# Softmax cores of a three-stage block: two ScalarE steps moved, and the output bias as one bf16 product

## Chip, cores and metric

One core of a Trainium2 chip. The time is device microseconds from the start to the end of one launch of the whole program. Three runs of the kernel before are known, and one profiled execution.

## What is computed

The input is 16 batches of 256 tokens with 128 channels. Three stages follow each other, each on `x + ...`: a feed-forward block, a linear attention, and the feed-forward block again with the same weights. The feed-forward block holds a causal softmax attention with 16 heads of 8 channels and an output bias, and a mixture of 8 experts of which each token takes 2:

```python
def attention(x, wq, wk, wv, wo, bo):
    ...
    attn = jax.nn.softmax(scores / np.sqrt(HEAD_DIM), axis=-1)
    ctx = jnp.einsum('bhqk,bkhd->bqhd', attn, v).reshape(b, t, EMB)
    return ctx @ wo + bo
def _L0_ffn_ref(...):
    h = layernorm(x, ln1_scale, ln1_shift)
    x = x + attention(h, wq, wk, wv, wo, bo)
    h = layernorm(x, ln2_scale, ln2_shift)
    x = x + moe_ff(h, gate_w, w1, w2, w3)
    return x
x = x + 0.5 * _L0_ffn_ref(_layernorm(x), ...)
x = x + _L0_attn_ref(_layernorm(x), ...)
x = x + 0.5 * _L0_ffn_ref(_layernorm(x), ...)
```

## The kernel before, in words

The program is written engine by engine: each of TensorE, ScalarE, VectorE, GpSimd and SyncE has a list of its own, in the order in which the code issues it, and waits on semaphores. Nothing reorders a list, so an instruction that waits holds back all that stands behind it on its engine.

The phases are numbered 0 (softmax), 1 (linear), 2 (softmax). A softmax phase has a front (projections of all 16 batches, through device memory), then the **core**, a loop over the batches `b`, then the experts. In the core an iteration has four steps `g`, of four heads each. One step of the core goes like this:

- TensorE, `natural` (lines 449 and 453): scores of step g+1, for the row maxima. VectorE, `maxima_far` and `maxima_near` (1083, 1092), takes their negative maxima.
- TensorE, `turned` (468, 472, 475): the transposed scores of step g with mask and maximum added. It waits until the exponential before has emptied its banks.
- ScalarE, `exps` (771): the exponential of 128x1536 into `pf`; then `p_high` (788): its fp16 part `p_hi`. VectorE, `p_low` (1100): the rest, `p_lo`.
- TensorE, `values` (516): both parts times the values, into `bank_pv`; ScalarE, `pv_read` (795), reads that after two steps.

Between these steps stand the links of a chain that belongs to earlier batches, and that goes through all engines: `denominators` on VectorE (1157) and the quotient `cx` on GpSimd (1547, 1551); `back_turn` (TensorE, 377) transposes it, `ctx_turned` (ScalarE, 801) copies it, `back_wo` (383 bias, 386 product) projects it; `back_y` (VectorE, 1169) adds, `back_stats` and `back_aggr` (1178 to 1186) take mean and variance; `back_rstd` (GpSimd, 1559 to 1562) takes the inverse root; **`n2_norm`** (ScalarE, 823) normalises; `back_h2` (TensorE, 412) transposes, `h2_turned` (ScalarE, 835) copies, `back_gate` (TensorE, 418) multiplies by the gate weights; **`gates_out`** (ScalarE, 852) copies the 128x16 gates; `choose_top` (VectorE, 1204) and what follows picks the two experts, and GpSimd scatters the tokens (1516). `keep_n2` (830) and `y_hat` (815) are two more copies on ScalarE. All transposes and products of this chain use one PSUM bank, `mx`, in turn: each fill waits until the one before has been read out, so `back_turn` of batch b-1 waits for `gates_out` of batch b-2.

In iteration b ScalarE does `n2_norm` and `gates_out` for batch b-2, and `ctx_turned` and `y_hat` for batch b-1. The first two iterations have none of the first kind. Iterations 4 to 15 are a loop on ScalarE; the last three batches' remains are finished behind the core. The bias was added by a float32 product of the identity with `bo_b`, a tile that has the bias in each row:

```python
if ph["soft"]:
    nc.tensor.matmul(mx[:, 0:T * P], ident[:, :], bo_b[:, :].unsqueeze(1).to_broadcast([P, T, P]), ...)
```

Of the kernel before, what the change touches and what calls it, by code (L numbers as in the profile page):

```python
# [13 lines left out]
BF16 = mybir.dt.bfloat16  # L14
U32 = mybir.dt.uint32
I32 = mybir.dt.int32
ALU = mybir.AluOpType
# [3 lines left out]
P = 128  # L21
B = 16
T = 2
# [51 lines left out]
def build(nc, x, Wq, Wk, Wv, Wo, ln1_s, ln1_b, wq, wk, wv, wo, bo, ln2_s, ln2_b, gate_w, w1, w2, w3, out):  # L75
    ctx = ExitStack()

    def sb(name, shape, dt=F32):
        return ctx.enter_context(nc.sbuf_tensor(name, shape, dt))

    with ctx:
# [27 lines left out]
        ones = sb("ones", [P, P], BF16)  # L109
# [5 lines left out]
        w_o = [sb(f"w_o{n}", [P, P]) for n in range(2)]  # L115
        ln = sb("ln", [P, 4])
        bo_b = sb("bo_b", [P, P])
        gw = sb("gw", [P, E])
        w12 = sb("w12", [P, E, 2, 2, HID], F16)
        w3s = sb("w3s", [P, 2, E, HC, P], F16)  # L120
# [90 lines left out]
        mx = mx_bank  # L211
# [11 lines left out]
        def sems(n, names):  # L223
# [1 line left out]


        shared = sems("all", "xn_in hi_in v_hi ht_in v_done qk_done v_out turn_done cx_in pv_out "
                             "turned exped p_hi_in p_lo_in pv_done")
        both = "filled emptied stats rstd cv_back cp_front qk_out "
        of_soft = both + "y_in scored negm_in stats2 rstd2 n2_in cp_back x_in "  # L230
        of_soft += "cv_route n2_kept top_in chosen_in ranked cp_slot scattered num_in rden_in"
        of_linear = both + "neg_in exp_in full_in k_turn_done k_nat_in state_done state_in carry_done carry_in"
        phases = [dict(shared, n=n, soft=soft, w=0 if soft else 1, back_links=1 if soft else 4,
                       **sems(n, of_soft if soft else of_linear)) for n, soft in enumerate((True, False, True))]
# [57 lines left out]
        def _(pe):  # L292
            def fill(ph, b, name):

                if not (isinstance(b, int) and b == 0 and name == "b1"):
                    pe.wait_ge(ph["emptied"], fill_no(ph, b, name))
# [82 lines left out]

            def back_wo(ph, b):  # L380
                fill(ph, b, "b3")
                if ph["soft"]:
                    nc.tensor.matmul(mx[:, 0:T * P], ident[:, :], bo_b[:, :].unsqueeze(1).to_broadcast([P, T, P]),
                                     start=True, stop=False, skip_group_check=True)
                for t in range(T):
                    ins = nc.tensor.matmul(mx[:, t * P:(t + 1) * P], cxt[:, t * P:(t + 1) * P], w_o[ph["w"]][:, :],
                                           start=(t == 0 and not ph["soft"]), stop=True, skip_group_check=True)
                ins.then_inc(ph["filled"], 1)
# [6 lines left out]
                ins.then_inc(last_ctx, 1)  # L395

            def last_bias():
                nc.tensor.matmul(psum[1][:, 0:T * P], ident[:, :], bo_b[:, :].unsqueeze(1).to_broadcast([P, T, P]),
                                 start=True, stop=False, skip_group_check=True)

            def last_wo(ph):
# [255 lines left out]
        def _(sc):  # L657
# [197 lines left out]
            def iteration(ph, b, place=4, turn=0):  # L855
                for g in range(S):
                    if ph["soft"] and g == 2 and place > 1:
                        h2_turned(ph, b - 2)
                    if ph["soft"] and g == 3 and place > 1:
                        gates_out(ph, b - 2)  # L860
                    if ph["soft"] and g == 3 and place > 0:
                        ctx_turned(ph, b - 1)
                    if g:
                        p_high(ph, b, g - 1)
                    elif place > 0:
                        p_high(ph, b - 1, S - 1)
                    exps(ph, b, g, (turn + g) % 3)
                    if ph["soft"] and g == 1 and place > 1:
                        n2_norm(ph, b - 2)
                    if g == 1 and place > 0:  # L870
                        pv_read(ph, b - 1, 1)
                    if ph["soft"] and g == 2 and place > 1:
                        keep_n2(ph, b - 2)
                    if ph["soft"] and g == 2 and place > 0:
                        y_hat(ph, b - 1)
                    if g == 3:
                        pv_read(ph, b, 0)
                    if not ph["soft"] and g == 3 and place > 0:
                        ctx_turned(ph, b - 1)
# [81 lines left out]
        def _(ve):  # L961
# [147 lines left out]
            def back_context(ph, b):  # L1109

                c = Chain(ve, ph["cv_back"], b * ph["back_links"])
                ve.wait_ge(ph["pv_out"], ph["n"] * (2 * B) + 2 * b + 2)
                if ph["soft"]:
                    nc.vector.tensor_tensor(num[:, :, :, :], pv_sb[:, :, :, 0:HD], pv_sb[:, :, :, HD + 1:VC], ALU.add)\
                        .then_inc(ph["num_in"], 1)
                    nc.vector.reciprocal(rden[:, :, :], pv_sb[:, :, :, HD]).then_inc(ph["rden_in"], 1)
                    ve.wait_ge(ph["num_in"], b + 1)
                    ve.wait_ge(ph["rden_in"], b + 1)
                else:
                    c.link(nc.vector.tensor_scalar(rden[:, :, :], pv_sb[:, :, :, HD], 1e-6, None, ALU.max))  # L1120
                    nc.vector.tensor_tensor(num[:, :, :, :], pv_sb[:, :, :, 0:HD], pv_sb[:, :, :, HD + 1:VC], ALU.add)
                    c.link(nc.vector.reciprocal(rden[:, :, :], rden[:, :, :]))
                nc.vector.tensor_tensor(cx[:, :, :].rearrange("p t (h d) -> p t h d", h=H), num[:, :, :, :],
                                        rden[:, :, :].unsqueeze(3).to_broadcast([P, T, H, HD]), ALU.mult)\
                    .then_inc(ph["cx_in"], 1)
# [328 lines left out]
        def _(gp):  # L1454
# [15 lines left out]
            def core_constants():  # L1470
# [23 lines left out]
                nc.gpsimd.iota(iota_e[:, :], pattern=[[1, E]], base=0, channel_multiplier=0,  # L1494
                               allow_small_or_imprecise_dtypes=True).then_inc(consts, 1)

            def slots(ph, b):

                c = Chain(gp, ph["cp_slot"], b * 5)
                gp.wait_ge(ph["ranked"], b + 1)  # L1500
                c.link(nc.gpsimd.tensor_tensor(at_slot[:, :, :, :], onehot2[:, b, :, :, :],
                                               pos[:, b, :, :].unsqueeze(2).to_broadcast([P, T, 2, E]), ALU.mult))
                for w in (4, 2, 1):
                    c.link(nc.gpsimd.tensor_tensor(at_slot[:, :, :, 0:w], at_slot[:, :, :, 0:w],
                                                   at_slot[:, :, :, w:2 * w], ALU.add))
                nc.gpsimd.tensor_copy(slot[:, T * b:T * (b + 1), :], at_slot[:, :, :, 0]).then_inc(ph["cp_slot"], 1)
# [34 lines left out]
            def back_context(ph, b):  # L1541

                gp.wait_ge(ph["pv_out"], ph["n"] * (2 * B) + 2 * b + 2)
                if b:
# [1 line left out]
                    gp.wait_ge(ph["filled"], fill_no(ph, b - 1, "b1") + 1)  # L1546
                nc.gpsimd.tensor_tensor(num[:, :, :, :], pv_sb[:, :, :, 0:HD], pv_sb[:, :, :, HD + 1:VC], ALU.add)\  # L1547
                    .then_inc(ph["num_in"], 1)
                gp.wait_ge(ph["num_in"], b + 1)
                gp.wait_ge(ph["rden_in"], b + 1)  # L1550
                nc.gpsimd.tensor_tensor(cx[:, :, :].rearrange("p t (h d) -> p t h d", h=H), num[:, :, :, :],
                                        rden[:, :, :].unsqueeze(3).to_broadcast([P, T, H, HD]), ALU.mult)\
                    .then_inc(ph["cx_in"], 1)
# [36 lines left out]
            def attention(ph):  # L1590
# [8 lines left out]
                if ph is phases[0]:  # L1599
# [5 lines left out]
                    nc.gpsimd.iota(iota_h[:, :], pattern=[[P, 2]], base=0, channel_multiplier=1,  # L1605
                                   allow_small_or_imprecise_dtypes=True).then_inc(consts, 1)
                    gp.wait_ge(w_in, weights_in)
                if ph["soft"]:
                    for b in range(B):
                        iteration(ph, b, place=b)  # L1610
# [175 lines left out]
```

## Time and profile before

| | us |
|---|---|
| three runs | 1265.7, 1273.05, 1269.52 (median 1269.52) |
| the profiled execution: its own time | 1268.13 |
| its span | 1266.4 |
| TensorE busy | 1005.4 (79%) |
| VectorE busy | 1004.3 (79%) |
| ScalarE busy | 809.9 (64%) |
| GpSimd busy | 606.8 (48%) |
| core of phase 0, first to last exponential | 69 to 344 |
| core of phase 2, the same | 804 to 1079 |

Busy time counts the stretches in which at least one instruction of an engine runs. The time before an instruction in which its engine stood idle is shown in brackets in a timeline, with what ended it. Rows of one engine overlap by some hundredths where the next instruction starts while the last one drains. The line numbers are those of the kernel before; in the changed kernel ScalarE's lines stand 4 higher.

### The profile page before, as it was taken

Reading aid. Unit: us, or ns where it says so; the run is one execution under the profiler, and the core shown is the slowest. Engines: PE = TensorE matmul, PEld = TensorE weight load, DVE = VectorE, ACT = ScalarE, POOL = GpSimd, SP = SyncE. Lnnn points to the kernel's source line nnn. Section 1 sums busy time; section 2 is a strip of 40 time slices with the busy share of each in tenths; the row PEclk is TensorE's granted clock in tenths of the full one; section 3 lists DMA queues with packets and bytes.
Section 4 is the critical chain, followed back from the end, with each engine's and each line's share of the span. In section 5 each row is a group of like instructions: output and inputs, shape, how many; then the busy total and the mean of one; then the engine's idle time right before and its main releaser. Section 6 shows DMA issues by size and latency. Waiting matters only on the chain.

```text
span 1266.4 us, 33806 instructions
## 1 busy us (share of the span) xinstructions
PE 1005.4 (79%) x11644; PEld 738.5 (58%) x11644; DVE 1004.3 (79%) x2199; ACT 809.9 (64%) x1282; POOL 606.8 (48%) x862
## 2 busy tenths in 40 slices
PE   2799999999829997476798967899999998389970
PEld 2577677677616665355455545677677776266650
DVE  5689999999867886775678775899999998578875
ACT  2679888888715555455555546688888888255550
POOL 4303677666754666210033340026777767646660
PEclk9989999999959999777878879999999999699995
DMA  3673233335112332343112104311111110123326
GB/s 108 220 238 108 90 115 116 116 95 173 32 42 79 90 88 60 121 135 103 60 52 68 56 12 157 95 36 50 50 46 40 42 52 15 41 79 89 88 63 204
DMA packets 146340, 111.58 MB, mean 88 GB/s; under 512 B 15664, under 2 KB 140848, under 8 KB 146224
## 3 DMA queue, kind: packets, MB, share of 16 engines
q1 hardware_dynamic: 124080, 78.70, 21.3%
q0 software_dynamic: 9088, 18.76, 4.5%
q10 hardware_dynamic: 13056, 12.59, 2.8%
q8 instruction: 71, 1.16, 0.4%
q14 instruction: 45, 0.37, 0.1%
HBM read 43.49 MB, written 59.82 MB: 82 GB/s over the span
## 4 chain that ended last, share of the span: by engine, by line
PE 36%; ACT 20%; DVE 17%; issue 14%; POOL 7%; DMA 3%; ACTq 2%; SPq 0%; POOLq 0%; DVEq 0%
PE banks L468 5%; PE banks L475 5%; POOL ys L1584 4%; PE bank_pv L516 4%; ACT p_hi L788 4%; PE banks L472 3%; PE banks L453 3%; ACT pf L771 3%; DVE p_lo L1403 3%; ACT pf L926 3%; DVE pf L1410 2%; DVE x_all L1046 2%; PE banks L449 2%; ACT n L823 2%; PE banks L488 2%
## 5 line engine op out<-in xcount | busy, mean ns | idle before, releaser
L771 ACT ACTIVATE pf<-banks 128x1536 f32<-128x1536 f32 x128 | 185.8, 1452 | 76.6 <-PE banks L475 69.0
L1100 DVE TENSOR_TENSOR p_lo<-pf,p_hi 128x1536 f16<-128x1536 f32 x128 | 223.5, 1746 | 9.9 <-ACT p_hi L788 8.6
L1584 POOL DMA_INDIRECT ys<-y_out,dest x156 | 149.8, 960 | 117.7 <-ACT y_out L932 92.7
L1516 POOL DMA_INDIRECT xs<-n_all,slot x128 | 174.6, 1364 | 54.5 <-issue 37.5
L788 ACT CAST p_hi<-pf 128x1536 f16<-128x1536 f32 x128 | 188.6, 1474 | 2.0
L475 PEld LDWEIGHTS banks<-ident,negm 128*128 128x128 f16 x1536 | 119.4, 98 | 79.2 <-issue 3.8
L1083 DVE TENSOR_REDUCE negm<-banks 128x4 f16<-128x1024 f32 x128 | 153.8, 1202 | 7.9 <-PE banks L453 7.6
L468 PE MATMUL banks<-qst,kst 96*128 96x512 f16 x384 | 148.3, 386 | 2.6 <-ACT pf L771 2.6
L475 PE MATMUL banks<-ident,negm 128*128 128x128 f16 x1536 | 149.8, 220 | 0.0
L453 PE MATMUL banks<-kst,qst 96*128 96x128 f16 x1536 | 128.5, 219 | 0.0
L453 PEld LDWEIGHTS banks<-kst,qst 96*128 96x128 f16 x1536 | 108.1, 98 | 31.5 <-issue 0.8
L610 PE MATMUL banks<-p_hi,w 128*128 128x256 f16 x624 | 120.0, 280 | 3.5 <-DVE p_lo L1396 3.5
L516 PE MATMUL bank_pv<-v_hl,p_hi 128*128 128x17 f16 x1792 | 110.4, 171 | 4.2 <-DVE p_lo L1100 3.4
L516 PE MATMUL bank_pv<-v_hl,p_lo 128*128 128x17 f16 x1792 | 109.9, 170 | 0.0
L516 PEld LDWEIGHTS bank_pv<-v_hl,p_hi 128*128 128x128 f16 x1792 | 104.3, 96 | 7.2 <-DVE p_lo L1100 4.2
L449 PE MATMUL banks<-maskb,identb 128*128 128x512 bf16 x256 | 97.8, 382 | 4.7 <-DVE p_lo L1000 2.9
L1525 POOL TENSOR_SCALAR rs<-mv 128x2 f32<-128x2 f32 (+4 forms) x27 | 6.2, 229 | 195.8 <-DVE mv L1146 121.1
L516 PEld LDWEIGHTS bank_pv<-v_hl,p_lo 128*128 128x128 f16 x1792 | 98.4, 96 | 1.9
L472 PE MATMUL banks<-maskt,identb 128*128 128x512 bf16 x256 | 98.5, 385 | 0.0
L920 ACT CAST p_hi<-pf 128x256 f16<-128x256 f32 x78 | 31.6, 405 | 87.0 <-DVE pf L1410 87.0
L1547 POOL TENSOR_TENSOR num<-pv_sb 128x256 f32<-128x256 f32 x30 | 20.0, 665 | 140.0 <-ACT pv_sb L795 139.8
L610 PE MATMUL banks<-p_lo,w 128*128 128x256 f16 x312 | 87.0, 279 | 0.0
(217 smaller groups left out, 2558.6 us busy)
## 6 DMA issues: line engine op xcount, KB each, us to landing
xs<-zeros SPq DMA_DIRECT2D x128, 130.0 KB
qk_d<-p_hi ACTq DMA_DIRECT2D x48, 256.0 KB, 2.1
x_nats<-xs SPq DMA_DIRECT2D x78, 130.0 KB
qst<-qk_d SPq DMA_DIRECT2D x192, 48.0 KB
kst<-qk_d SPq DMA_DIRECT2D x48, 192.0 KB
pf<-ys SPq DMA_DIRECT2D x32, 256.0 KB, 3.1
v_hl<-v_all SPq DMA_DIRECT2D x48, 136.0 KB
qk_d<-p_lo SPq DMA_DIRECT2D x96, 64.0 KB, 1.7
```

Source lines behind the costliest of these rows:

```text
L453: ins = nc.tensor.matmul(banks_n[:, c, j * P:(j + 1) * P], qst[0:KR, place[0], g, j, tq * P:(tq + 1) * P], kst[0:KR, place[0], g, tk * P:( ...
L468: ins = nc.tensor.matmul(banks_t[:, c, :], kst[0:KR, place[0], g, tk * P:(tk + 1) * P], qst[0:KR, place[0], g, :, tq * P:(tq + 1) * P], st ...
L472: nc.tensor.matmul(banks_t[:, c, :], identb[:, :], maskt[:, :, :].rearrange("p a b -> p (a b)"), start=False, stop=False, skip_group_check ...
L475: ins = nc.tensor.matmul(banks_t[:, c, j * P:(j + 1) * P], negm[:, g % 2, tq, j:j + 1].to_broadcast([P, P]), ident16[:, :], start=False, s ...
L516: ins = nc.tensor.matmul(bank_pv[:, o:o + VC], src[:, c, j, :], v_hl[:, place[0], tk, h, :], start=(i == 0 and ph["soft"]), stop=(i == len ...
L610: ins = nc.tensor.matmul(psum[2 * (t % 2) + w][:, hc * TS:(hc + 1) * TS], w12[:, bass.ds(e, 1), w, pw, hc * P:(hc + 1) * P] .rearrange("p ...
L771: nc.scalar.activation(pf[:, g % 2, :, :, :].rearrange(flat), banks_t[:, :, :].rearrange("p a b -> p (a b)"), ACT.Exp, scale=HD ** -0.5).t ...
L788: nc.scalar.copy(p_hi[:, g % 2, :, :, :].rearrange(flat), pf[:, g % 2, :, :, :].rearrange(flat))\
L1083: nc.vector.tensor_reduce(negm[:, g % 2, 1, :], banks_n[:, 1:3, :].rearrange("p c (h k) -> p h c k", h=GH), AX.XY, ALU.max, negate=True).t ...
L1100: nc.vector.tensor_tensor(lo, pf[:, g % 2, :, :, :].rearrange(flat), hi, ALU.subtract)\
L1516: nc.gpsimd.indirect_dma_start(xs, bass.IndirectOffsetOnAxis(ap=slot[:, T * b + t, k:k + 1], axis=0), n2_all[:, T * b + t, :], None).then_ ...
L1584: nc.gpsimd.indirect_dma_start(ys, bass.IndirectOffsetOnAxis(ap=dest[:, t % YB, h:h + 1], axis=0), y_out[:, t % YB, h, :], None).then_inc( ...
```

## The change

Four things are changed.

1. In the ScalarE loop of a softmax core, `n2_norm` of step 1 stands ahead of the exponential of that step, and no longer behind it.
2. `gates_out` leaves the beginning of step 3 and stands right behind the exponential of step 2, ahead of `keep_n2` and `y_hat`.
3. The bias product: GpSimd splits `bo_b` once, at the start, into three bf16 parts that lie in rows 0, 32 and 64 of a tile that is zero elsewhere. TensorE multiplies a bf16 matrix of ones by that tile, in one product in place of the float32 one. It waits once for the parts (`consts`, 4).
4. Two semaphores of the softmax phases are shared between them, with another count to wait for.

```diff
+            def bias_rows():
+                c.link(nc.gpsimd.memset(bo_rows[:, :], 0.0))
+                for n, row in enumerate((0, 32, 64)):
+                    c.link(nc.gpsimd.tensor_copy(bo_part[:, :], bo_b[:, :]))
+                    ins = nc.gpsimd.tensor_copy(bo_rows[row:row + 1, :], bo_part[row:row + 1, :])
+                    c.link(ins)
+                    if n < 2:
+                        c.link(nc.gpsimd.tensor_tensor(bo_b[:, :], bo_b[:, :], bo_part[:, :], ALU.subtract))
+                gp.sem_inc(consts, 1)
...
             def back_wo(ph, b):
                 fill(ph, b, "b3")
+                if ph is phases[0] and isinstance(b, int) and b == 0:
+                    pe.wait_ge(consts, 4)
                 if ph["soft"]:
-                    nc.tensor.matmul(mx[:, 0:T * P], ident[:, :], bo_b[:, :].unsqueeze(1).to_broadcast([P, T, P]),
+                    nc.tensor.matmul(mx[:, 0:T * P], ones[:, :], bo_rows[:, :].unsqueeze(1).to_broadcast([P, T, P]),
...
                     if ph["soft"] and g == 2 and place > 1:
                         h2_turned(ph, b - 2)
-                    if ph["soft"] and g == 3 and place > 1:
-                        gates_out(ph, b - 2)
                     if ph["soft"] and g == 3 and place > 0:
                         ctx_turned(ph, b - 1)
...
-                    exps(ph, b, g, (turn + g) % 3)
                     if ph["soft"] and g == 1 and place > 1:
                         n2_norm(ph, b - 2)
+                    exps(ph, b, g, (turn + g) % 3)
                     if g == 1 and place > 0:
                         pv_read(ph, b - 1, 1)
                     if ph["soft"] and g == 2 and place > 1:
+                        gates_out(ph, b - 2)
                         keep_n2(ph, b - 2)
...
-                    ve.wait_ge(ph["num_in"], b + 1)
-                    ve.wait_ge(ph["rden_in"], b + 1)
+                    ve.wait_ge(ph["num_in"], ph["n"] // 2 * B + b + 1)
+                    ve.wait_ge(ph["rden_in"], ph["n"] // 2 * B + b + 1)
```

ScalarE's list, in the body of the loop over batches 4 to 15, from the fp16 part of step 0 to that of step 2 (`n` is the normalised token, `gates` the gate values, `n_all` what is kept for the scatter). Before:

```order
L788 CAST p_hi<-pf 128x1536
L766 REGISTER_ALU
L771 ACTIVATE pf<-banks 128x1536
L823 ACTIVATE n<-y,rs 128x128 x2
L795 COPY pv_sb<-bank_pv 128x2x136
...
L771 ACTIVATE pf<-banks 128x1536
L830 ISA
L830 COPY n_all<-n 128x2x128
L812 REGISTER_ALU
...
L849 REGISTER_ALU
L852 COPY gates<-bank_mx 128x16
L800 REGISTER_ALU
L801 COPY cxt<-bank_mx 128x256
```

The same place in the changed kernel:

```order
L792 CAST p_hi<-pf 128x1536
L827 ACTIVATE n<-y,rs 128x128 x2
L770 REGISTER_ALU
L775 ACTIVATE pf<-banks 128x1536
L799 COPY pv_sb<-bank_pv 128x2x136
...
L775 ACTIVATE pf<-banks 128x1536
L853 REGISTER_ALU
L856 COPY gates<-bank_mx 128x16
L834 ISA
L834 COPY n_all<-n 128x2x128
...
L804 REGISTER_ALU
L805 COPY cxt<-bank_mx 128x256
```

The normalisation has passed one exponential, and the copy of the gates has passed the three copies of `keep_n2` and `y_hat`; nothing else changed places on ScalarE. TensorE's list at the end of step 3, before:

```order
L383 MATMUL bank_mx<-bo_b,ident 128x256
L386 MATMUL bank_mx<-w_o,cxt 128x128 x2
L448 ISA
L449 MATMUL banks<-maskb,identb 128x512
```

and in the changed kernel:

```order
L387 MATMUL bank_mx<-bo_rows,ones 128x256
L390 MATMUL bank_mx<-w_o,cxt 128x128 x2
L452 ISA
L453 MATMUL banks<-maskb,identb 128x512
```

The bias product stands where it stood, with other operands.

## Rows read from the trace of the kernel before

**Rows 1.** Windows: length, then PE, PEld, DVE, ACT, POOL busy, PEclk, DMA share, GB/s

```profile
202.12:219.70 17.58, 16.35 (x239) 12.52 (x238) 16.19 (x32) 14.65 (x19) 12.17 (x16) 1.00 0.35 107
```

**Rows 2.** Waits from 100 to 340 us: total, times, longest

```profile
DVE top L1204 <- ACT gates L852: 11.8, 14, 0.8
...
PE bank_mx L377 <- ACT gates L852: 9.6, 14, 1.8
PE bank_mx L412 <- ACT n L823: 8.9, 14, 0.7
```

**Rows 3.** Timeline of VectorE, one iteration: start, length, [idle before, releaser]

```profile
205.19 0.14 DVE L1186 BATCH_NORM_AGGREGATE mv<-st 128x2 f32<-128x6 f32 x1
205.25 1.72 DVE L1100 TENSOR_TENSOR p_lo<-pf,p_hi 128x1536 f16<-128x1536 f32 x1
...
211.18 0.35 DVE L1157 RECIPROCAL rden<-pv_sb 128x32 f32<-128x32 f32 x1 [0.32 <-ACT pv_sb L795]
...
213.43 1.76 DVE L1100 TENSOR_TENSOR p_lo<-pf,p_hi 128x1536 f16<-128x1536 f32 x1 [0.23 <-ACT p_hi L788]
216.03 0.17 DVE L1204 MAX8 top<-gates 128x8 f32<-128x8 f32 x1 [0.84 <-ACT gates L852]
...
218.46 1.75 DVE L1100 TENSOR_TENSOR p_lo<-pf,p_hi 128x1536 f16<-128x1536 f32 x1
```

**Rows 4.** Timeline of ScalarE, the same iteration

```profile
208.66 1.45 ACT L771 ACTIVATE pf<-banks 128x1536 f32<-128x1536 f32 x1 [0.60 <-PE banks L475]
210.01 0.87 ACT L823 ACTIVATE n<-y,rs 128x128 f32<-128x128 f32 x2
210.78 0.37 ACT L795 COPY pv_sb<-bank_pv 128x272 f32<-128x272 f32 x1
211.48 0.56 ACT L835 ACTIVATE h2t<-bank_mx,ln 128x256 f32<-128x256 f32 x1 [0.33 <-PE bank_mx L412]
...
213.30 1.45 ACT L771 ACTIVATE pf<-banks 128x1536 f32<-128x1536 f32 x1
...
215.72 0.16 ACT L852 COPY gates<-bank_mx 128x16 f32<-128x16 f32 x1
...
216.68 1.48 ACT L788 CAST p_hi<-pf 128x1536 f16<-128x1536 f32 x1
```

**Rows 5.** Timeline of TensorE, the same iteration

```profile
211.00 0.43 PE L412 MATMUL bank_mx<-ident,n 128*128 128x128 f32 x2 [0.66 <-ACT n L823]
211.28 0.38 PE L468 MATMUL banks<-qst,kst 96*128 96x512 f16 x1
211.50 0.38 PE L472 MATMUL banks<-maskt,identb 128*128 128x512 bf16 x1
...
213.64 0.59 PE L418 MATMUL bank_mx<-gw,h2t 128*128 128x8 f32 x4
...
215.93 0.44 PE L377 MATMUL bank_mx<-ident,cx 128*128 128x128 f32 x2 [0.57 <-ACT gates L852]
...
218.58 0.68 PE L383 MATMUL bank_mx<-bo_b,ident 128*128 128x256 f32 x2
219.10 0.61 PE L386 MATMUL bank_mx<-w_o,cxt 128*128 128x128 f32 x4
```

**Rows 6.** Timeline of GpSimd, the same iteration, then three rows of other places

```profile
205.53 1.53 POOL L1559 TENSOR_SCALAR rs<-mv 128x2 f32<-128x2 f32 x1 [2.03 <-DVE mv L1186]
...
208.13 0.20 POOL L1562 TENSOR_TENSOR rs<-rs 128x2 f32<-128x2 f32 x1
...
99.00 0.23 POOL L1559 TENSOR_SCALAR rs<-mv 128x2 f32<-128x2 f32 x1 [8.79 <-DVE mv L1186]
...
1066.43 2.92 POOL L1516 DMA_INDIRECT xs<-n_all,slot  x1 [0.56 <-issue]
...
88.83 0.67 POOL L1547 TENSOR_TENSOR num<-pv_sb 128x256 f32<-128x256 f32 x1 [43.99 <-ACT pv_sb L795]
```

**Rows 7.** Windows, columns as in the first group: in the last iteration of phase 0

```profile
339.00:341.00 2.00, 1.95 (x11) 1.21 (x11) 0.95 (x9) 1.50 (x2) 1.60 (x2) 0.60 0.10 33
```

More of the change, by code:

```diff
@@ L117, in build @@
         bo_b = sb("bo_b", [P, P])
+        bo_part = sb("bo_part", [P, P], BF16)
+        bo_rows = sb("bo_rows", [P, P], BF16)
         gw = sb("gw", [P, E])
@@ L227, in build @@
         shared = sems("all", "xn_in hi_in v_hi ht_in v_done qk_done v_out turn_done cx_in pv_out "
-                             "turned exped p_hi_in p_lo_in pv_done")
+                             "turned exped p_hi_in p_lo_in pv_done num_in rden_in")
         both = "filled emptied stats rstd cv_back cp_front qk_out "
         of_soft = both + "y_in scored negm_in stats2 rstd2 n2_in cp_back x_in "
-        of_soft += "cv_route n2_kept top_in chosen_in ranked cp_slot scattered num_in rden_in"
+        of_soft += "cv_route n2_kept top_in chosen_in ranked cp_slot scattered"
         of_linear = both + "neg_in exp_in full_in k_turn_done k_nat_in state_done state_in carry_done carry_in"
@@ L397, in last_bias @@
             def last_bias():
-                nc.tensor.matmul(psum[1][:, 0:T * P], ident[:, :], bo_b[:, :].unsqueeze(1).to_broadcast([P, T, P]),
+                nc.tensor.matmul(psum[1][:, 0:T * P], ones[:, :], bo_rows[:, :].unsqueeze(1).to_broadcast([P, T, P]),
                                  start=True, stop=False, skip_group_check=True)
@@ L1548, in back_context @@
                     .then_inc(ph["num_in"], 1)
-                gp.wait_ge(ph["num_in"], b + 1)
-                gp.wait_ge(ph["rden_in"], b + 1)
+                gp.wait_ge(ph["num_in"], ph["n"] // 2 * B + b + 1)
+                gp.wait_ge(ph["rden_in"], ph["n"] // 2 * B + b + 1)
                 nc.gpsimd.tensor_tensor(cx[:, :, :].rearrange("p t (h d) -> p t h d", h=H), num[:, :, :, :],
@@ L1607, in attention @@
                     gp.wait_ge(w_in, weights_in)
+                    bias_rows()
                 if ph["soft"]:
```

## The prediction

> **What bounds the kernel now.** I read the windows first, then the waits of one softmax core, then the timelines of one iteration, engine by engine. Almost every iteration of the two cores looks like the one from 202.12 to 219.70 us: 17.58 us, in which TensorE is busy for 16.35, VectorE for 16.19 and ScalarE for 14.65, at a granted clock of 1.00, TensorE's upper level of 2.4 GHz [rows 1]. So VectorE and TensorE are both nearly full, and what is left to gain is their waits. The waits of phase 0's core say what they wait for: VectorE for the gates, 14 times; TensorE for the gates, 14 times, and for the normalised `n`, 14 times [rows 2]. In the timeline the reader is to see that VectorE stands 0.32 us ahead of the reciprocal, 0.23 ahead of the second `p_lo` and 0.84 ahead of `top`: 1.39 us, just what its busy time leaves of the iteration [rows 3]. TensorE stands 0.66 us ahead of the transpose of `n` and 0.57 ahead of the transpose of `cx` [rows 5].
>
> The cause is ScalarE's order. GpSimd has the inverse root ready at 208.33 [rows 6], but ScalarE first runs an exponential from 208.66 and begins `n` at 210.01; and the gates, ready on TensorE at 214.23 [rows 5], are copied at 215.72, behind two other steps [rows 4].
>
> **The change, part by part.** I move one iteration forward, with durations and distances of the rows.
>
> *`n2_norm` ahead of the exponential.* It can begin at about 208.43: the end on GpSimd and 0.1 us for the signal, between the 0.03 that the reciprocal takes behind `pv_sb` and the 0.20 that GpSimd takes behind the variance [rows 3, 4, 6]. What stands behind `n` begins 0.77 us after it (210.01 to 210.78), so the exponential begins at 209.20, **0.54 late**: it had waited 0.60 us for TensorE anyway, and now waits for GpSimd instead [rows 4]. It ends at 210.65. `pv_read` follows 1.35 after its beginning and ends at 210.92, 0.23 earlier than now, since `n` no longer stands between; of VectorE's 0.32 some 0.09 is left. TensorE has `n` when it comes to the transpose at 210.34, loses nothing there, and then waits for the late exponential until some 0.05 past 210.65. So the scores of step 2 begin at 210.70 and not at 211.28, **0.58 earlier** [rows 5]. The second `p_lo` waited for its fp16 part, which was ready 2.65 behind the beginning of `pv_read` (210.78 to 213.43); in these lay 0.33 of ScalarE's wait for the transpose of `n`, which now comes in time [rows 4]. So the fp16 part is ready at 210.55 + 2.65 - 0.33 = 212.87, and VectorE comes to the `p_lo` at 213.43 - 0.23 - 0.23 = 212.97: its wait of 0.23 goes, by a margin of 0.1.
>
> *`gates_out` behind the exponential of step 2.* TensorE has the gates 0.58 earlier, at 213.65. The exponential begins at 212.70, as its scores come 0.58 earlier too (13.30 less that is 12.72), and 1.35 later, at 214.05, ScalarE is free for the copy: the gates are there 0.40 before. The copy ends at 214.21. VectorE comes to `top` at 216.03 - 0.84 - 0.46 = 214.73: its wait of 0.84 goes. TensorE comes to the transpose of `cx` at 215.93 - 0.57 - 0.58 = 214.78: its wait of 0.57 goes. Queued behind the new wait for the gates are `keep_n2`, `y_hat`, `ctx_turned` and the fp16 part of step 2; that part comes 1.15 earlier with the transpose, at 215.53 for 216.68, and ends at 217.01. VectorE comes to it at 218.46 - 1.30 = 217.16 [rows 3]. It is just in time, and the next thing that would be late.
>
> *The bias product.* Two passes of float32 take 0.52 us, from 218.58 to 219.10; a bf16 product of 512 columns passes in 0.22 (211.28 to 211.50 to the next) [rows 5], so 256 columns take 0.11 (an estimate). TensorE gains 0.41 a batch. Alone that is worth nothing, as VectorE is the fuller engine once the waits are gone; but it takes TensorE's share of an iteration from 16.35 to 15.94, below VectorE's. Without it TensorE would stop the gain at 17.58 - 0.66 - 0.57 = 16.35, which is 1.23.
>
> *The sum of one iteration.* VectorE gets back 0.23 + 0.23 + 0.84 = 1.30. Its rows overlap by some 0.08 where it waits for nothing (the `p_lo` at 205.25 begins before the variance ends at 205.33 [rows 3]), which each removed wait may give back too, up to 0.24 in all; the fp16 part that ends at 217.01 caps this at about 1.4. I take **1.35**. The lower bound is 0.84 + 0.08, when only the wait for the gates goes; the upper is 1.39 + 0.24 = 1.63. The iterations of the first kind are 14 in each core, 28 in all [rows 2]: 28 x 1.35 = **37.8 us**, with 26 and 45.6 at the ends.
>
> *Small terms.* In the last iteration TensorE waits 1.8 us for the gates [rows 2], having no scores of a next batch, and runs the scores behind that at a granted clock of 0.60, part of it at the lower level of 1.2 GHz [rows 7]. There more goes: between 0 and 3 us per core, which GpSimd's scatters behind it partly hold back. I take 1 in all. Building the bias rows costs GpSimd nine small operations, each between the 0.20 of the smallest row and the 0.67 of a 128x256 sum: 2 to 6 us, inside the 43.99 us that it waits for its first context [rows 6]; without that cover it would cost those 2 to 6 us once. TensorE's one new wait stands behind that first context. The shared semaphores cost nothing: the same waits with other counts.
>
> Against the profiled execution's own 1268.1 us (span 1266.4 and 1.7 around it) that gives 1268.1 - 38.8 = 1229.3. It lies 1.4 below the median of the runs shown, 1269.5, so I say **1230 us**.
>
> **Row and rule at one place.** The first instruction of the inverse root takes 1.53 us beside a `p_lo` that runs from 205.25, and 0.23 where VectorE runs none at its start; so 1.3 us of the time to the inverse root is GpSimd standing beside VectorE [rows 3, 6]. That stretch was off ScalarE's path and is now on it. I keep it as the row has it, since the chain of four still lies between the same two `p_lo`s: it ends at 208.33, and the next `p_lo` ends at 210.86 and so begins near 209.1.
>
> The Trainium skill (GPSIMD Engine Reference, Specifications) says that GpSimd shares its interfaces to SBUF with VectorE and contends with instructions that read two inputs there; this trace agrees, 1.53 against 0.23 us. By that rule alone any of the four could be held, and the sum would then be that of the third rival.
>
> **The rivals.**
>
> 1. *Only the gates pay.* The exponential that is 0.54 late could pass its delay on to the second `p_lo` and to the reciprocal. For it: the fp16 part is ready at 212.87 against 212.97, a margin of 0.1. Against: ScalarE no longer has `n` between that exponential and what follows. Then 0.92 a batch is left, 26 us: about 1242.
> 2. *The delay isn't made up at all.* If the 0.54 also passes on to the gates, 0.84 - 0.54 = 0.30 a batch is left: 1260. Against: the scores of step 2 follow `n` as well as the exponential, and both come earlier.
> 3. *GpSimd is held twice.* If the shift lays a second instruction of the inverse root beside the next `p_lo`, 1.3 us more comes onto ScalarE's path: 1.35 - 1.3 is nothing, about 1267. Against: both ends hang on the same variance, and 0.8 lies between.
> 4. *Slower: GpSimd comes late.* ScalarE now stands at its wait for the inverse root with an exponential queued behind it. If GpSimd is still in its scatters when the variance is there, each further us is a us of the iteration. It has 2.03 us to spare there now, some 0.7 after the gain [rows 6]. It loses from 0.7 + 1.35 = 2.05 us of added scatter time a batch on. The longest scatter takes 2.92 [rows 6]; if that much is added in each batch, the root is 2.22 late, 0.87 more than the gain: 28 x 0.87 = 24 us slower, 1292. Against: it takes a whole scatter, or two stretched ones, in each batch.
> 5. *More than forecast.* All overlaps come back and the last iterations gain 3 us each: 1268.1 - 45.6 - 6 = 1217.
>
> That the change doesn't do what it says is excluded by the printed order, which has both steps where the diff puts them.
>
> **How the numbers follow.** The forecast's own range is 1219 to 1238 (1.05 to 1.63 a batch, with the small terms): 0.64. The first rival with its surroundings, 1238 to 1252: 0.18. The second 0.05, the third 0.06, the fourth 0.03, the fifth beyond 1219: 0.04. The range that holds 8 of 10 reaches from 1219 to 1252. A measurement of this kernel can tell about 0.5% from no change, 6.3 us. Faster by more than that: forecast, first, second (at 1260 it is 0.7%) and fifth, 0.91. Within it: the third, 0.06. Slower: the fourth, 0.03.
>
> **What would show it.** Right: iterations of 16.1 to 16.4 us from one variance to the next; `top` without a wait for the gates; TensorE's transposes of `n` and `cx` without a wait for ScalarE; the exponential of step 1 beginning 0.8 us behind `n`; the bias product at 0.11 us; VectorE idle for 0.1 to 0.3 us an iteration. Wrong, step by step: `p_lo` of step 1 or 2 waiting longer than 0.2 us for `p_hi` (rivals 1 and 2), the inverse root taking over 3.1 us behind the variance (rival 3), GpSimd starting it later than 0.2 us behind the variance (rival 4). The forecast as a whole is wrong if iterations stay above 16.8 us.

## The result and the profile after

The changed kernel takes 1224.05 us (median of 4 runs, 1222.91 to 1226.4) against 1268.75 us for the kernel before: 0.9648 of its time, with a 95% interval from 0.9615 to 0.968. In the profiled executions the span falls from 1266.4 to 1221.7 us. From the first to the last variance, phase 0's core falls from 255.27 to 232.86 us and phase 2's from 254.85 to 232.66: 22.41 + 22.19 = 44.6 of the 44.7 us lie there. An iteration, from one variance to the next, takes 16.06 us (median) for 17.61; some take up to 16.27, and the first three of phase 0 16.34 to 16.40.

One ordinary iteration of phase 0, in the view of windows (columns as in [rows 1]):

```profile
162.96:179.00 16.04, 15.68 (x244) 12.03 (x241) 16.02 (x32) 14.48 (x19) 12.20 (x15) 1.00 0.40 118
```

VectorE is busy for 16.02 of 16.04 us; before, it was 16.19 of 17.58. Its timeline, to be read beside [rows 3]:

```profile
162.96 0.15 DVE L1189 BATCH_NORM_AGGREGATE mv<-st 128x2 f32<-128x6 f32 x1
163.03 1.72 DVE L1103 TENSOR_TENSOR p_lo<-pf,p_hi 128x1536 f16<-128x1536 f32 x1
...
166.89 1.75 DVE L1103 TENSOR_TENSOR p_lo<-pf,p_hi 128x1536 f16<-128x1536 f32 x1
168.65 0.35 DVE L1160 RECIPROCAL rden<-pv_sb 128x32 f32<-128x32 f32 x1
...
170.59 1.75 DVE L1103 TENSOR_TENSOR p_lo<-pf,p_hi 128x1536 f16<-128x1536 f32 x1
172.26 0.16 DVE L1207 MAX8 top<-gates 128x8 f32<-128x8 f32 x1
...
174.71 1.76 DVE L1103 TENSOR_TENSOR p_lo<-pf,p_hi 128x1536 f16<-128x1536 f32 x1
```

All three brackets of [rows 3] are gone: no wait ahead of the reciprocal, the second `p_lo` or `top`. ScalarE's timeline, beside [rows 4]:

```profile
166.14 0.88 ACT L827 ACTIVATE n<-y,rs 128x128 f32<-128x128 f32 x2 [0.51 <-POOL rs L1576]
166.92 1.43 ACT L775 ACTIVATE pf<-banks 128x1536 f32<-128x1536 f32 x1
168.25 0.37 ACT L799 COPY pv_sb<-bank_pv 128x272 f32<-128x272 f32 x1
168.52 0.57 ACT L839 ACTIVATE h2t<-bank_mx,ln 128x256 f32<-128x256 f32 x1
...
170.45 1.45 ACT L775 ACTIVATE pf<-banks 128x1536 f32<-128x1536 f32 x1
171.80 0.17 ACT L856 COPY gates<-bank_mx 128x16 f32<-128x16 f32 x1
...
173.19 1.48 ACT L792 CAST p_hi<-pf 128x1536 f16<-128x1536 f32 x1
```

The normalisation now waits 0.51 us for GpSimd's root, and the gates are copied right behind the exponential without a wait. Two places are just in time: `pv_sb` ends at 168.62 and its reader begins at 168.65; the fp16 part ends at 174.67 and its reader begins at 174.71. TensorE and GpSimd, beside [rows 5, 6]:

```profile
167.74 0.39 PE L416 MATMUL bank_mx<-ident,n 128*128 128x128 f32 x2
168.49 0.38 PE L472 MATMUL banks<-qst,kst 96*128 96x512 f16 x1 [0.36 <-ACT pf L775]
...
172.41 0.39 PE L379 MATMUL bank_mx<-ident,cx 128*128 128x128 f32 x2
...
175.01 0.27 PE L387 MATMUL bank_mx<-bo_rows,ones 128*128 128x256 bf16 x1
175.12 0.61 PE L390 MATMUL bank_mx<-w_o,cxt 128*128 128x128 f32 x4
```

```profile
163.31 1.53 POOL L1573 TENSOR_SCALAR rs<-mv 128x2 f32<-128x2 f32 x1 [0.77 <-DVE mv L1189]
...
165.91 0.20 POOL L1576 TENSOR_TENSOR rs<-rs 128x2 f32<-128x2 f32 x1
```

TensorE's two waits of [rows 5] are gone, one of 0.36 for the late exponential has come, and the bias product is followed by the next 0.11 us behind its begin. The last iteration of a core gains more, 17.39 to 14.70 us in phase 0 and 17.36 to 14.83 in phase 2. A window of 6 us in phase 0's, around TensorE's wait for the gates, first before, then after (not the same work):

```profile
334.20:340.20 6.00, 4.21 (x53) 3.03 (x53) 4.64 (x13) 5.15 (x10) 4.86 (x8) 0.93 0.00 0
```

```profile
316.00:322.00 6.00, 4.26 (x76) 3.40 (x76) 4.74 (x15) 6.00 (x10) 4.83 (x7) 1.00 0.04 12
```

TensorE's long wait for the gates there, 1.8 us in [rows 2], is 0.66 now. Over the whole of this iteration the granted clock is 1.00, where it was 0.90.

### The profile page after: what moved, and what is told of

It reads as the page before. It is cut to its first block, busy times and chain, and to the rows that moved or that the text cites. A ratio compares the mean times of both kernels' runs of the same rounds, so it can differ in the third digit from the quotient of the medians.

```text
span 1221.7 us, 33752 instructions
## 1 busy us (share of the span) xinstructions
PE 985.2 (81%) x11612; PEld 726.5 (59%) x11612; DVE 1000.7 (82%) x2199; ACT 804.4 (66%) x1282; POOL 605.2 (50%) x871
## 4 chain that ended last, share of the span: by engine, by line
PE 29%; DVE 21%; issue 17%; POOL 14%; ACT 14%; DMA 3%; ACTq 1%; DVEq 1%; SPq 0%; POOLq 0%
POOL ys L1598 4%; PE banks L472 4%; ACT pf L775 4%; PE bank_pv L520 3%; PE banks L479 3%; POOL rs L1573 3%; DVE p_lo L1406 3%; ACT pf L929 3%; DVE pf L1413 2%; PE banks L476 2%; PE banks L457 2%; DVE x_all L1049 2%; PE banks L492 2%; PE banks L495 2%; POOL xs L1530 2%
## 5 line engine op out<-in xcount | busy, mean ns | idle before, releaser
L1095 DVE TENSOR_REDUCE negm<-banks 128x4 f16<-128x512 f32 x128 | 86.2, 673 | 0.0
```

## The experiments

All ratios are to the kernel before, timed on the same chip (1265.82 to 1267.55 us beside the experiments, 1268.75 beside the change); "iteration" is the median from one variance to the next.

**The parts, one by one.** Each kernel is the kernel before with the named part alone, or with both moves and the float32 bias. The edits are those parts of the diff that stands ahead of the prediction; the kernel with the bias alone also has the shared semaphores:

```diff
# normalisation alone
+                    n2_norm(ph, b - 2)
                     exps(ph, b, g, (turn + g) % 3)
# gates alone
                     exps(ph, b, g, (turn + g) % 3)
+                    gates_out(ph, b - 2)
                     keep_n2(ph, b - 2)
# bias alone
-                    nc.tensor.matmul(mx[:, 0:T * P], ident[:, :], bo_b[:, :].unsqueeze(1).to_broadcast([P, T, P]),
+                    nc.tensor.matmul(mx[:, 0:T * P], ones[:, :], bo_rows[:, :].unsqueeze(1).to_broadcast([P, T, P]),
```

Normalisation alone:

> Only the normalisation is moved ahead of the exponential; the copy of the gates and the float32 bias stay as before. Loop theory (the iteration of before was as long as the round from TensorE through ScalarE back to TensorE, so each part takes off what it takes off that round): the scores of step 2 come 0.58 us earlier, an iteration takes 17.0 us, 28 x 0.58 = 16 us, about 1252. VectorE theory (the prediction's: what counts are the waits of VectorE): 0.46 comes back at the reciprocal and at the second p_lo, 13 us, about 1256, with a longer wait for the gates. Rival (the exponential that begins 0.54 late is not made up): no gain, 1268 or more.

Gates alone:

> Only the copy of the gates is moved behind the exponential of step 2; the normalisation and the float32 bias stay as before. Loop theory: TensorE's wait of 0.57 us for the gates goes, its wait of 0.66 for the normalised tokens stays, an iteration takes 17.0 us, 16 us in all, about 1253, and VectorE waits elsewhere for what it does not get. VectorE theory: its wait of 0.84 for the gates goes and 0.08 of overlap with it, 26 us, about 1243. Rival (ScalarE now stands at the gates): a wait of ScalarE ahead of the gates, no gain.

Both moves, float32 bias:

> Both moves, with the float32 bias of before. Prediction: TensorE stops the gain at 16.35 us an iteration, 1.23 x 28 = 34 us, about 1234. From the rows of the changed kernel, where TensorE is busy for 15.68 of 16.04 and stands 0.36 at an exponential: 15.68 + 0.41 = 16.1, about 1226, and TensorE no longer waits. If the bias did not matter at all: 1224.

Bias alone:

> Only the bias product is changed; both steps of ScalarE stay where they were. Prediction (alone worth nothing): 1268, an iteration stays at 17.58 us. Loop theory: the 0.41 us lies on the round from TensorE to ScalarE and back, so an iteration takes 17.17 us, 28 x 0.41 = 11.5 us, about 1257, and VectorE's wait for the gates shrinks from 0.84 to about 0.4.

| kernel | us | ratio, 95% | iteration | VectorE's waits in it |
|---|---|---|---|---|
| before | 1268.75 | 1 | 17.61 | 0.32 + 0.23 + 0.84 |
| bias alone | 1256.31 | 0.991 (0.9877 to 0.9944) | 17.18 | 0.23 + 0.82 |
| normalisation alone | 1245.91 | 0.9847 (0.9819 to 0.9875) | 16.95 | 0.82 |
| gates alone | 1243.06 | 0.982 (0.9769 to 0.9871) | 16.80 | 0.45 + 0.23 |
| both moves | 1224.04 | 0.9653 (0.9628 to 0.9679) | 16.09 | none |
| all (the change) | 1224.05 | 0.9648 (0.9615 to 0.968) | 16.06 | none |

One window each, in the order of bias, normalisation, gates, both moves:

```profile
169.84:187.02 17.18, 15.94 (x242) 12.16 (x239) 16.13 (x33) 14.65 (x19) 12.16 (x15) 1.00 0.36 110
```

```profile
163.88:180.82 16.94, 16.29 (x244) 12.42 (x241) 16.10 (x33) 14.64 (x19) 11.84 (x15) 1.00 0.36 112
```

```profile
166.76:183.56 16.80, 16.14 (x245) 12.48 (x242) 16.12 (x33) 14.45 (x18) 13.72 (x15) 1.00 0.35 113
```

```profile
164.46:180.54 16.08, 16.08 (x245) 12.37 (x242) 16.06 (x32) 14.48 (x18) 12.21 (x15) 1.00 0.38 118
```

Neither theory has all of it. The loop theory has the bias alone (17.17 for the measured 17.18) and the normalisation (17.0 for 16.95), but not the gates (17.0 for 16.80). The VectorE theory has the gates (1243 us), but expects nothing of the bias, and 0.46 of the normalisation, which gives 0.66. An iteration is the busy time and the waits of any engine, as a matter of counting; what the rows show is that VectorE's busy time stays at 16.02 to 16.19 us in all of these kernels, so that each part is worth about the waits that it takes from VectorE. The gates alone make the one at the reciprocal a little longer. The bias alone pays since the exponential of step 0 waits for TensorE, and the reciprocal's wait hangs behind that exponential. ScalarE with the bias alone, where this wait was 1.43 before, and VectorE in the same iteration, with no wait at the reciprocal:

```profile
169.37 1.45 ACT L775 ACTIVATE pf<-banks 128x1536 f32<-128x1536 f32 x1 [1.02 <-PE banks L479]
```

```profile
175.44 0.35 DVE L1161 RECIPROCAL rden<-pv_sb 128x32 f32<-128x32 f32 x1
...
177.69 1.76 DVE L1104 TENSOR_TENSOR p_lo<-pf,p_hi 128x1536 f16<-128x1536 f32 x1 [0.23 <-ACT p_hi L792]
180.27 0.17 DVE L1208 MAX8 top<-gates 128x8 f32<-128x8 f32 x1 [0.82 <-ACT gates L856]
```

**Are the parts additive?** With the normalisation moved, the bias and the move have the same wait to take away, so by that sum the bias should add nothing to it. The theory I then held, a round through TensorE and ScalarE, says the opposite. The edit is against the changed kernel, as all those that follow:

```diff
+                    if ph["soft"] and g == 3 and place > 1:
+                        gates_out(ph, b - 2)
...
-                        gates_out(ph, b - 2)
                         keep_n2(ph, b - 2)
```

> The changed kernel with the gates' copy back at its old place behind step 2's cast: the normalisation ahead of its exponential and the bf16 bias, without the third part. Round theory (the old iteration is as long as the round TensorE, ScalarE, TensorE, and each part takes its own piece out of it until VectorE is full at 16.0): 17.61 less 0.64 and 0.41 is 16.55 an iteration, some 28 x 1.05 = 29 us below the kernel before: 1238 us. Rival (VectorE's queue decides, the bias adds nothing to the normalisation): 16.95 an iteration as with the normalisation alone, 1246 us.

1247.87 us, 0.9836 (0.9801 to 0.987), iteration 16.95: the same as the normalisation alone. VectorE's one wait left is that for the gates:

```profile
174.17 0.17 DVE L1208 MAX8 top<-gates 128x8 f32<-128x8 f32 x1 [0.82 <-ACT gates L856]
```

The round theory falls, and the sum over VectorE's waits has passed a test that it could have failed. ScalarE shows why the bias is worth nothing here, with the normalisation alone and then with the bias beside it:

```profile
167.05 0.88 ACT L823 ACTIVATE n<-y,rs 128x128 f32<-128x128 f32 x2 [0.29 <-POOL rs L1562]
```

```profile
167.14 0.88 ACT L827 ACTIVATE n<-y,rs 128x128 f32<-128x128 f32 x2 [0.70 <-POOL rs L1577]
```

The exponential of step 0 comes 0.41 us earlier with the bias, and ScalarE then waits 0.41 longer for GpSimd's root, which hangs on VectorE's variance and not on TensorE.

**What bounds the changed kernel.** VectorE is full, but its reciprocal also begins right when ScalarE has copied `pv_sb`, at the end of the chain variance, root, normalisation, exponential. Four kernels ask which of the two holds it. In their expectations theory A is that VectorE alone does, theory B, the tie, that both do, and theory C that the chain alone does. The first leaves out work of VectorE, the residual add of batches 0 to 13 (those rows of the output keep their old `x`). The second makes the root late. The third puts the variance ahead of the near maxima, and the add, which stood in the next step, ahead of the variance. The fourth leaves the add out, and puts the statistics ahead of the far maxima and the variance ahead of the near ones:

```diff
# 1: the residual add left out
-                    if soft and g == 1 and place > 1:
-                        x_step(ph, b - 2)
# 2: root later
+                nc.gpsimd.tensor_tensor(late[:, :], half[:, 0:T], half[:, 0:T], ALU.pow)
                 c.link(nc.gpsimd.tensor_scalar(rs2[:, 0, :], mv2[:, :, 1], EPS, None, ALU.add))
# 3: variance earlier
+                    if soft and g == 0 and place > 1:
+                        x_step(ph, b - 2)
+                        back_aggr(ph, b - 2)
                     if ahead:
                         maxima_near(ph, *ahead)
-                    if soft and g == 0 and place > 1:
-                        back_aggr(ph, b - 2)
-                    if soft and g == 1 and place > 1:
-                        x_step(ph, b - 2)
# 4: statistics and variance earlier, the add left out
+                    if soft and g == 0 and place > 1:
+                        back_stats(ph, b - 2)
                     if ahead:
                         maxima_far(ph, *ahead)
-                    if soft and g == 0 and place > 1:
-                        back_stats(ph, b - 2)
...
+                    if soft and g == 0 and place > 1:
+                        back_aggr(ph, b - 2)
                     if ahead:
                         maxima_near(ph, *ahead)
-                    if soft and g == 0 and place > 1:
-                        back_aggr(ph, b - 2)
-                    if soft and g == 1 and place > 1:
-                        x_step(ph, b - 2)
```

> The changed kernel with VectorE's residual add (x_all<-y,x_all 128x256, L1194, 0.33 us of VectorE's time in each iteration) left out for batches 0 to 13 of both softmax cores; those rows of the output keep their old x. Theory A (VectorE alone is the bound, 16.02 of 16.04 us busy): the iteration falls by the whole 0.33 to about 15.71, TensorE's 15.7 next, and 28 iterations bring about 9 us: 1215 us. Theory B (a tie: the round from the variance over GpSimd's inverse root, ScalarE's normalisation and exponential to the row sums is as long as VectorE's queue up to the reciprocal): the reciprocal (L1160) then waits some 0.3 us for the copied row sums, the iteration stays at 16.0 and the time at about 1224 us.

1225.81 us, 0.9669 (0.9638 to 0.9701), iteration 16.05: nothing gained. VectorE's saved 0.33 us stands ahead of the reciprocal:

```profile
165.19:181.23 16.04, 15.68 (x244) 12.03 (x241) 15.68 (x31) 14.48 (x19) 12.97 (x15) 1.00 0.37 118
```

```profile
170.88 0.35 DVE L1160 RECIPROCAL rden<-pv_sb 128x32 f32<-128x32 f32 x1 [0.36 <-ACT pv_sb L799]
```

> The changed kernel with one more power of 0.72 us on GpSimd ahead of the inverse root's own, into a tile that nobody reads: ScalarE gets rs 0.7 us later in each iteration, VectorE's and TensorE's work is the same. Theory A (VectorE alone is the bound, the root has room): the iteration stays at 16.0 to 16.2, the time at 1224 to 1228 us. Theory B (tie): each iteration is longer by most of the 0.72, about 16.6 to 16.75, and the time is 1241 to 1244 us; the reciprocal of the row sums waits for ScalarE's copy.

1286.17 us, with single runs from 1279.61 to 1304.48, and 1.015 (1.0091 to 1.0209): much more than either theory. The quieter iterations take 16.97, others 18.5 to 21.3. GpSimd in one of the latter, of 19.92:

```profile
198.47 2.04 POOL L1574 TENSOR_TENSOR late<-half 128x2 f32<-128x2 f32 x1 [0.76 <-DVE mv L1190]
...
201.09 0.71 POOL L1577 TENSOR_TENSOR rs<-rs,half 128x2 f32<-128x2 f32 x1
201.87 2.00 POOL L1578 TENSOR_TENSOR rs<-rs 128x2 f32<-128x2 f32 x1
```

and VectorE beside it:

```profile
198.21 1.73 DVE L1104 TENSOR_TENSOR p_lo<-pf,p_hi 128x1536 f16<-128x1536 f32 x1
...
202.07 1.75 DVE L1104 TENSOR_TENSOR p_lo<-pf,p_hi 128x1536 f16<-128x1536 f32 x1
206.42 0.35 DVE L1161 RECIPROCAL rden<-pv_sb 128x32 f32<-128x32 f32 x1 [2.60 <-ACT pv_sb L800]
```

The root has no room, as the tie says, but the price was mis-sized. Two instructions of the root are held by a subtraction of VectorE. The added power ends at 200.51, 0.57 behind one that ends at 199.94 (a power alone takes 0.71); this hold stands in place of the one that the first instruction had. The last product takes 2.00 instead of 0.20 and ends at 203.87, after a subtraction that ends at 203.82. In a quiet iteration of the same run it escapes:

```profile
184.90 0.34 POOL L1578 TENSOR_TENSOR rs<-rs 128x2 f32<-128x2 f32 x1
```

```profile
185.11 1.75 DVE L1104 TENSOR_TENSOR p_lo<-pf,p_hi 128x1536 f16<-128x1536 f32 x1
```

It begins 0.21 us ahead of the subtraction there, and 0.20 ahead in the held one: a hundredth decides. The hold is the prediction's third rival, brought about by a root that is 0.9 us later. It costs more than its 1.8 us: VectorE's waits for the row sums and for the gates are 2.60 and 1.00 in the held iteration, 0.94 and nothing in the quiet one.

> The changed kernel with the same work in another order on VectorE: the variance's aggregation stands ahead of the near maxima (0.6 us) of its group, so GpSimd's root can begin some 0.6 us earlier against the subtractions. Theory A (VectorE alone is the bound) and theory B (tie, both must be relaxed): nothing gained, 16.0 an iteration and 1224 us. Theory C (only the round over the root is the bound, and VectorE is full by its pace): 0.3 us an iteration or more, to about 1215 us.

1222.86 us, 0.9649 (0.9618 to 0.968), iteration 16.08: nothing gained, as both theories A and B have it. GpSimd, then VectorE, show what became of the head start:

```profile
177.54 0.24 POOL L1572 TENSOR_SCALAR rs<-mv 128x2 f32<-128x2 f32 x1 [0.51 <-DVE mv L1189]
177.86 1.81 POOL L1573 TENSOR_SCALAR rs<-mv 128x2 f32<-128x2 f32 x1
```

```profile
177.26 0.66 DVE L1095 TENSOR_REDUCE negm<-banks 128x4 f16<-128x512 f32 x1
177.84 1.75 DVE L1103 TENSOR_TENSOR p_lo<-pf,p_hi 128x1536 f16<-128x1536 f32 x1
```

The first instruction runs free beside the maxima, 0.24 us; the second begins 0.02 behind the subtraction and ends 0.08 behind it. So 0.57 of head start brings the normalisation 0.29 nearer to the subtraction (begin to begin, 2.82 for 3.11). The run doesn't decide on theory C, as it has not eased the chain: from the variance to the end of `pv_sb` it takes 5.95 for 5.66 in the changed kernel (162.96 to 168.62), and VectorE's way from the reciprocal to the next variance only 0.26 less, 10.09 for 10.35, with the add now in it. What speaks against theory C is VectorE's own row in the changed kernel: of 16.04 us it has 0.02 to lose.

> The changed kernel with both relaxed: the variance ahead of the maxima of its group, and the residual add of batches 0 to 13 left out (those rows of the output keep their old x). Theory A (VectorE alone): like the run that only leaves the add out, about 15.71 an iteration and 1215 us. Theory B (tie): only this run gains, 15.7 to 15.8 an iteration, where TensorE's busy 15.7 is next, 1215 to 1217 us, while the run that only leaves the add out stays near 1224 us.

1219.55 us, 0.9626 (0.9596 to 0.9656), iteration 15.87: the only one of the four that is shorter, as the tie says, by 0.18 and not by 0.33.

```profile
160.60:176.47 15.87, 15.69 (x243) 12.04 (x241) 15.79 (x32) 14.47 (x18) 12.32 (x16) 1.00 0.39 120
```

VectorE, TensorE with a wait of 0.18 for the exponential, and the chain over the root stand within 0.2 us of each other there. So the tie of VectorE and the chain rests on the first kernel, where VectorE had room and the chain held it, and on VectorE's full row; the fourth agrees with it, for 0.2 us an iteration and some 5 us in all. The interval of its ratio overlaps that of the changed kernel; beside the third kernel, on the same chip, all its runs are shorter (1216.27 to 1220.1 against 1222.19 to 1224.78).

**A version of its own** takes that add off VectorE and keeps the output: it has the order of the fourth kernel, ScalarE halves `y`, and GpSimd adds it.

```diff
+                nc.scalar.mul(yh[:, :, :], y2[:, :, :], 0.5).then_inc(ph["half_in"], 1)
...
                         keep_n2(ph, b - 2)
+                        half_y(ph, b - 2)
...
+                nc.gpsimd.tensor_tensor(x_all[:, b, :, :], x_all[:, b, :, :], yh[:, :, :], ALU.add)
```

> A version of its own: the changed kernel with the variance ahead of the maxima of its group, and the residual add taken off VectorE for batches 0 to 13 of both softmax cores: ScalarE halves y right behind the copy of the normalised rows (a 128x256 copy, 0.37 us), GpSimd adds it one batch later between its last scatter and the numerators (0.66 us, where it now waits 0.8 for the copied row sums). Tie theory (VectorE's 0.33 and the head start of the root both count, and the two engines have room): 15.87 an iteration as in the run without the add, 1218 to 1220 us. Rival (the moved work comes back, as GpSimd and VectorE hold each other up, or GpSimd gets late): 16.0 to 16.3 an iteration, 1223 to 1231 us.

1232.74 us, 0.9728 (0.9702 to 0.9755), iteration 16.17: slower than the changed kernel. The halving stands in front of the fp16 part of step 2, and VectorE waits for that; GpSimd's sum takes 1.43, where 0.66 was expected:

```profile
191.40 1.76 DVE L1112 TENSOR_TENSOR p_lo<-pf,p_hi 128x1536 f16<-128x1536 f32 x1 [0.20 <-ACT p_hi L793]
```

```profile
184.15 1.43 POOL L1580 TENSOR_TENSOR x_all<-x_all,yh 128x256 f32<-128x256 f32 x1
```

That is not all of the loss. The profiled execution is 10.4 us longer than that of the changed kernel (1232.1 for 1221.7), and only 4.5 of it lie in the two cores; the rest, 5.1 of it between them, stays unexplained.

The next run moves the halving in front of the normalisation, where ScalarE waits for the root; the last is the changed kernel beside it.

```diff
+                        half_y(ph, b - 2)
                         n2_norm(ph, b - 2)
...
-                        half_y(ph, b - 2)
```

> The version of its own once more, with ScalarE's halving of y put ahead of the normalisation, into the time in which ScalarE waits for the inverse root, and no longer in front of the fp16 part of step 2. Theory (in the version before only that fp16 part came late, VectorE waited 0.20 us for it; VectorE's queue without the add is 15.8 to 15.9): the wait goes and the iteration is 15.87 to 15.95, 1219 to 1222 us. Rival (GpSimd's added sum, 1.43 us beside VectorE's subtractions instead of 0.66, is what costs): 16.1 to 16.2 an iteration, 1229 to 1233 us as in the version before.

> The changed kernel itself beside the version of its own on the same chip: 16.05 an iteration and 1224 us; if the version of its own gains 0.1 to 0.17 an iteration, it lies 3 to 5 us below this one.

1356.08 us, 1.0718 (1.0694 to 1.0741), against 1221.93 us, 0.9669 (0.9645 to 0.9693), for the changed kernel. Iterations take 20.7 to 23.2 us, and neither theory saw why. The halved tile is one buffer, and GpSimd empties it behind the root and a scatter, while ScalarE now fills it ahead of the normalisation. GpSimd, then ScalarE:

```profile
172.73 0.20 POOL L1591 TENSOR_TENSOR rs<-rs 128x2 f32<-128x2 f32 x1
173.48 1.07 POOL L1540 DMA_INDIRECT xs<-n_all,slot  x1 [0.56 <-issue]
174.59 1.42 POOL L1581 TENSOR_TENSOR x_all<-x_all,yh 128x256 f32<-128x256 f32 x1
```

```profile
176.04 0.42 ACT L841 ACTIVATE yh<-y 128x256 f32<-128x256 f32 x1 [2.91 <-POOL x_all L1581]
```

The root is ready at 172.93, and the normalisation begins at 176.37. A second buffer would take this wait away; it wasn't tried, so whether the add can be moved at a gain stays open.

## Why the prediction came out as it did

- **The bound.** VectorE's idle time as the thing to gain was the right reading: VectorE's busy time hardly changes in the kernels of the first table, and what each gains is VectorE's waits.
- **The normalisation ahead.** The exponential begins 0.78 us behind `n`, as forecast (0.77). TensorE's new wait of 0.36 is the forecast's too (210.34 to 210.70). The second `p_lo` has no wait. The reciprocal has none either, where 0.09 was forecast.
- **The gates.** `top`, the transpose of `cx` and the copy itself stand without a wait. "It is just in time, and the next thing that would be late" holds: the fp16 part is 0.04 ahead of its reader, and the halving in front of it, 0.32 us from its begin to the next, made VectorE wait 0.20.
- **The bias: two steps missed.** The price of 0.11 is right. "Alone that is worth nothing" is wrong: alone it takes 0.43 from an iteration, and 0.9% from the time. I looked at TensorE's share and not at who waits for TensorE at that place: the exponential of step 0 did, and behind it the reciprocal. "Without it TensorE would stop the gain at 16.35" is wrong too: with both moves and the float32 bias the iteration is 16.09. TensorE's busy time was no floor: a product's row of 0.38 us is followed after 0.22 where nothing waits, but one ahead of a wait counts whole (at 209.74 and 209.96 in the kernel before), and with the waits gone the same work fills 16.08 us. TensorE has no wait left in that kernel, 16.08 of 16.08. So in the finished kernel the bias adds 0.03 us an iteration and nothing that the runs can tell. Neither step entered the sum, so the time came out in spite of them.
- **The size.** The term of 1.35 was too small. VectorE's waits of 1.39 fell to 0.02, and 0.17 of its busy time went with them (16.19 to 16.02, of at most 0.24 forecast): 1.54 in a quiet iteration. So the iterations lie just below the 16.1 to 16.4 named as the sign of being right, and VectorE's idle time below the 0.1 to 0.3. The cap of about 1.4 by the fp16 part of step 2 was too low: it ends 11.71 us behind the variance (162.96 to 174.67), where the forecast has 11.82 (205.19 to 217.01). Over the 13 ordinary iterations of each core, with some that a longer `p_lo` stretches, the gain is (229.58 - 210.00 + 229.04 - 209.80) / 26 = 1.49, or 38.8 us; the forecast for 26 is 35.1. The last iterations and the step behind them gave 44.6 - 38.8 = 5.8 us, where two more iterations and 1 us make 3.7. Together the cores gain 44.6 us, 5.8 more than the 38.8 of the forecast.
- **The rivals.** The first two are excluded by the `p_lo` without a wait. The third doesn't occur: the root ends 3.00 us behind the variance. It is real, though: a root that is 0.9 later is held a second time in many iterations, by 1.8 us and not 1.3. The fourth doesn't occur: GpSimd begins 0.20 behind the variance and had waited 0.77, close to the 0.7 forecast; the version with the halving early shows its kind, ScalarE waiting for GpSimd, by another instruction. Of the fifth most of the overlaps came back; the last iterations fell 0.3 to 0.5 short of its 3 us, and some of the ordinary ones were stretched, so that the time lies between it and the forecast.
- **Small terms.** The nine operations that build the bias rows lie at 44.96 to 48.30 us on GpSimd, inside its long wait for the first context.

## What to carry to other kernels

Where one engine is nearly full, list its waits in one iteration and ask of each part of a change which of them it takes away: parts that feed the same wait don't add up (normalisation and bias here), parts that feed different ones do (normalisation and gates). Once the waits are gone, look for what ends at the same moment as that engine's queue, since taking work off only one of two tied paths gives nothing. A cheaper instruction on an engine that isn't the fullest is priced by who waits behind it, not by that engine's share of busy time.

## What the runs showed of the hardware

The hold of GpSimd by VectorE is all or nothing in these traces. An operation of GpSimd of 0.20 to 0.25 us that begins inside VectorE's 1.75 us subtraction of two inputs ends 0.05 to 0.1 us behind that subtraction: 1.53 us for 0.23 where it began 0.28 behind its begin, 1.81 where it began 0.02 behind. One of 0.20 that began 0.20 ahead took 2.00, one that began 0.21 ahead escaped with 0.34. A longer one ends later by its own work, as the power of 0.71 does, 0.57 behind. In none of the 14 traces does an operation of GpSimd, scatters aside, begin inside such a subtraction and end inside it. Beside VectorE's maxima, which read one input, an operation of 0.23 takes 0.24. The Trainium skill (SBUF — State Buffer, SBUF: two separate sides) states that the pair of ports that the two share is held for a whole instruction and not divided. The rows here agree, 1.53, 1.81 and 2.00 us for 0.20 to 0.23. It goes the other way too: where GpSimd's quotient ran from 186.43 to 187.06, a subtraction of VectorE that began in it took longer.

```profile
186.43 0.63 POOL L1565 TENSOR_TENSOR cx<-num,rden 128x256 f32<-128x256 f32 x1
```

```profile
186.65 2.02 DVE L1103 TENSOR_TENSOR p_lo<-pf,p_hi 128x1536 f16<-128x1536 f32 x1
```

That is 2.02 for 1.75 us, and iterations of 16.27 for 16.05 come with it.
